# Splitting a multiplication of the state-space scan between VectorE and GpSimd in a two-layer Perceiver kernel

### What is the reference?

```python
D_MODEL, D_INNER, D_STATE = (128, 256, 16)
dt, Bm, Cm = jnp.split(x_dbl, [DT_RANK, DT_RANK + D_STATE], axis=-1)
delta = jax.nn.softplus(dt @ dt_proj_w.T + dt_proj_b)
A = -jnp.exp(A_log)
deltaA = jnp.exp(delta[..., None] * A)
deltaBu = delta[..., None] * Bm[:, :, None, :] * u[..., None]
def step(h, inp):
    dA, dBu, Ct = inp
    h = dA * h + dBu
    return (h, jnp.einsum('bdn,bn->bd', h, Ct))
...
y = jnp.transpose(ys, (1, 0, 2)) + u * D
y = y * jax.nn.silu(res)
```

### What was edited?

GpSimd makes the last 128 columns of each half of the drive (of 512), VectorE the first 384. GpSimd reads B from SBUF: ScalarE copies those 128 columns out of the bank into a new tile `b_rows` with two buffers, two steps ahead. VectorE still reads B from PSUM, but now waits for ScalarE's copy, not for the matmul, so that the copy has been made before the bank is filled again. A scan waits for both parts of the drive. GpSimd makes its part of step i+1 ahead of the product of step i.

```diff
+    DCOL = 3 * SBLK // 4
...
+        bs = sb("b_rows", [P, 2, SBLK - DCOL])
...
-            return x.rearrange("p (o f) -> p o f", o=1).to_broadcast([P, 2, SBLK])
+            return x.rearrange("p (o f) -> p o f", o=1).to_broadcast([P, 2, x.shape[1]])
...
+                def b_rows(i):
+
+                    act.wait_ge(s_bm, i + 1)
+                    wait(act, s_dp, i - 1)
+                    act.activation(bs[:, i % 2, :], Bp[:, DCOL:], ACT.Copy).then_inc(s_b, 1)
+
+                b_rows(0)
+                b_rows(1)
                 act.wait_ge(s_z, 1)
                 for i, (k, n) in enumerate(steps):
...
                     act.activation(cs[:, i % 2, :], Cp[:], ACT.Copy).then_inc(s_c, 1)
+                    if i + 2 < NSTEP:
+                        b_rows(i + 2)
...
                 def drive(i):
 
                     k, n = steps[i]
-                    dve.wait_ge(s_bm, i + 1)
+                    dve.wait_ge(s_b, i + 1)
                     wait(dve, s_h, i - 1)
-                    dve.tensor_tensor(dB[:, i % 2], v["du"][:, :, block(k)], both(Bp[:]), ALU.mult).then_inc(s_db, 1)
+                    dve.tensor_tensor(dB[:, i % 2, :, 0:DCOL], v["du"][:, :, k * SBLK:k * SBLK + DCOL],
+                                      both(Bp[:, 0:DCOL]), ALU.mult).then_inc(s_db, 1)
 
                 def scan(i):
 
                     dve.wait_ge(s_da, i + 1)
                     dve.wait_ge(s_db, i + 1)
+                    dve.wait_ge(s_dp, i + 1)
...
+                def drive(i):
+
+                    k, n = steps[i]
+                    pool.wait_ge(s_b, i + 1)
+                    wait(pool, s_h, i - 1)
+                    pool.tensor_tensor(dB[:, i % 2, :, DCOL:], v["du"][:, :, k * SBLK + DCOL:(k + 1) * SBLK],
+                                       both(bs[:, i % 2, :]), ALU.mult).then_inc(s_dp, 1)
+
+                drive(0)
                 for i, (k, n) in enumerate(steps):
+                    if i + 1 < NSTEP:
+                        drive(i + 1)
                     pool.wait_ge(s_c, i + 1)
                     pool.wait_ge(s_h, i + 1)
                     wait(pool, s_y, i - 1)
```

More of the change, by code:

```diff
@@ L1624, in ssm_scan_stage @@
         Yp = ps("y_ps", [P, 2, SBLK])
-        s_bm, s_cm, s_c, s_da, s_db, s_h, s_hc, s_y, s_yu, s_z = (
+        s_bm, s_cm, s_c, s_da, s_db, s_h, s_hc, s_y, s_yu, s_z, s_b, s_dp = (
             sem(n) for n in ("b_ps", "c_ps", "c_rows", "decay", "drive", "states", "states_c", "y_ps", "y_u",
-                             "decay_zero"))
+                             "decay_zero", "b_rows", "drive_pool"))
         steps = [(k, n) for k in range(NBK) for n in range(NS)]
```

### What did one profiled run look like?

How to read it: one execution, slowest core, us unless ns; L and a number is a source line. 1 busy time by engine, 2 the same in 40 slices (tenths; PEclk the granted TensorE clock), 3 DMA queues, 4 the chain that set the end, 5 groups by cost and what they waited for, 6 DMA issues and landing times. The chain is left out here.

```text
span 1692.0 us, 28348 instructions
## 1 busy us (share of the span) xinstructions
PE 1343.6 (79%) x8131; PEld 1038.2 (61%) x8134; DVE 1125.3 (67%) x2407; ACT 869.9 (51%) x2059; POOL 849.4 (50%) x968
## 2 busy tenths in 40 slices
PE   5999999574883699999999999753877784627994
PEld 4888898363662599999999999411222233324663
DVE  5777775645336476676776676578999995874444
ACT  4777776441322466666666666464545454721221
POOL 4454553322664466665665665403666663023552
PEclk8999999676996799999999999865999997557997
DMA  3222221420112100000000000100000002020113
GB/s 84 61 67 65 66 65 38 101 77 21 44 44 69 45 22 19 18 21 18 20 20 16 20 21 2 33 0 1 0 1 0 0 0 100 1 75 24 37 37 90
DMA packets 91971, 61.07 MB, mean 36 GB/s; under 512 B 13554, under 2 KB 86135, under 8 KB 91888
## 3 DMA queue, kind: packets, MB, share of 16 engines
q1 hardware_dynamic: 86320, 50.60, 10.9%
q0 software_dynamic: 4992, 9.32, 2.1%
q10 hardware_dynamic: 576, 0.13, 0.0%
HBM read 43.19 MB, written 17.73 MB: 36 GB/s over the span
## 5 line engine op out<-in xcount | busy, mean ns | idle before, releaser
L633 POOL TENSOR_TENSOR x_probs<-x_probs,x_recip_den 128x578 f32<-128x578 f32 (+1 forms) x192 | 213.6, 1112 | 226.2 <-DVE x_recip_den L541 226.2
L1748 POOL TENSOR_TENSOR ss_states_c<-ss_states,ss_c_rows 128x1024 f32<-128x1024 f32 x64 | 151.3, 2365 | 96.3 <-DVE ss_states L1716 86.2
L1666 PE MATMUL ss_y_ps<-ss_states_c,all_ident 128*128 128x512 f32 x256 | 137.3, 662 | 44.5 <-POOL ss_states_c L1748 35.5
L310 PE MATMUL x_probs_T_ps<-all_ident,x_probs 128*96 128x128 f32 (+2 forms) x1152 | 159.8, 275 | 11.7 <-POOL x_probs L633 4.8
L424 ACT ACTIVATE x_probs_T_hi<-x_probs_T_ps 97x768 fp32r<-97x768 f32 x128 | 103.9, 811 | 101.6 <-PE x_probs_T_ps L310 101.6
L560 DVE TENSOR_TENSOR x_probs_T_lo<-x_probs_T_ps,x_probs_T_hi 97x768 fp32r<-97x768 f32 x128 | 122.5, 957 | 48.8 <-ACT x_probs_T_hi L424 46.2
L310 PEld LDWEIGHTS x_probs_T_ps<-all_ident,x_probs 128*96 128x96 f32 (+2 forms) x1152 | 134.6, 137 | 26.8 <-issue 12.0
L1716 DVE TENSOR_TENSOR_SCAN ss_states<-ss_decay,ss_drive 128x1024 f32<-128x1024 f32 x64 | 146.0, 2282 | 0.0
L415 ACT ACTIVATE x_probs<-x_scores,x_neg_max 128x289 f32<-128x289 f32 x256 | 125.8, 500 | 4.5 <-DVE x_neg_max L534 3.0
L323 PE MATMUL x_values_ps<-x_probs_T_hi,x_ctx_rows_hi 96*128 96x256 f32 (+1 forms) x384 | 119.1, 310 | 1.2 <-DVE x_probs_T_lo L560 0.8
L275 PE MATMUL x_keys_T_ps<-all_QT,all_M 128*128 (+1 forms) x768 | 109.7, 289 | 13.0 <-PEq L735 6.6
(11 more groups left out here) (427 smaller groups left out, 3600.7 us busy)
## 6 DMA issues: line engine op xcount, KB each, us to landing
x_ctx_rows<-in_ctx SPq DMA_DIRECT2D x64, 96.0 KB
kv_a<-x_normed_rows SPq DMA_DIRECT2D x64, 96.0 KB
x_ctx_rows<-kv_a SPq DMA_DIRECT2D x64, 96.0 KB
moe1w_w_in_T<-in_moe_w_in_T SPq DMA_DIRECT2D x8, 512.0 KB, 6.9
x_ctx_rows<-in_ctx SPq DMA_DIRECT2D x64, 32.5 KB
kv_b<-x_normed_rows SPq DMA_DIRECT2D x64, 32.5 KB
x_ctx_rows<-kv_b SPq DMA_DIRECT2D x64, 32.5 KB
moe0w_w_in_T<-in_moe_w_in_T SPq DMA_DIRECT2D x8, 256.0 KB, 3.8
```

The costliest lines, as they stand in the source:

```text
L310: last = pe.transpose(Tp[0:rows[c], o // 512, o % 512:o % 512 + P], Pr[:, par(j), r, cols[c]:cols[c] + rows[c]], w["ident"][:])
L633: pool.tensor_tensor(Pr[:, par(j)], Pr[:, par(j)], RD[:, par(j), :].rearrange("p (r o) -> p r o", o=1).to_broadcast([P, 2, KEYS]), ALU.mul ...
L1666: last = pe.matmul(Yp[:, h, :], w["ident"][:], HC[:, i % 2, h, :], start=(n == 0), stop=(n == NS - 1))
L1748: pool.tensor_tensor(HC[:, i % 2], H[:, i % 2], both(cs[:, i % 2, :]), ALU.mult).then_inc(s_hc, 1)
```

### What were the times without the change?

| | |
|---|---|
| time, median of 3 runs (lowest to highest) | 1691.99 us (1688.39 to 1700.39) |
| the profiled execution: its own time, its span | 1693.84 us, 1692.0 us |
| mean granted TensorE clock, as a share of full speed | 0.888 |
| busy over the span: TensorE, VectorE, ScalarE, GpSimd | 1343.6, 1125.3, 869.9, 849.4 us |
| scans: first start, last start | 1168.8, 1399.0 us |

### What was predicted before the run?

The prediction took VectorE to set the pace, with drive and scan making a 3.52 us step. Saving 17 us, less 4 for the gate multiply and 2 for the clock, gave 11 us less: 1681 us, range 1670 to 1696.

### Faster or slower?

Run time went down by 0.5%.

| | before | after |
|---|---|---|
| time, median (20 runs each) | 1693.53 us | 1684.53 us |
| ratio, 95% interval | | 0.995 (0.9939 to 0.9962) |
| span of the profiled execution | 1692.0 us | 1681.9 us |
| busy: VectorE, ScalarE, GpSimd | 1125.3, 869.9, 849.4 us | 1110.6, 875.7, 892.5 us |
| mean granted TensorE clock | 0.888 | 0.884 |

What follows compares the result with a forecast made beforehand.

Steps and rivals of the forecast that it cites:

- class (within 1%): Whole kernel: time change within 1% given chance 0.67, against 0.23 for faster and 0.10 for slower by over 1%.
- main term: Undisturbed steps: VectorE loses 256 of 1,024 drive columns, step 3.52 to 3.25 us, 64 steps save 17 us.
- terms of what is given back: Losses set against the saving: about 4 us for the gate multiply and about 2 us where the clock falls.
- gate term: Once a block GpSimd's 2.3 us gate multiply precedes a piece of drive: scan 1.2 us late, three times, about 4 us.
- GpSimd had the room: Each step on GpSimd: product plus the 0.73 us piece of drive need about 3.05 us, fitting under 3.25.
- ScalarE has room for a short copy: Each step on ScalarE: the copy of B rows fits; no cost for it in the forecast's sum.
- its rival: Copy ahead of decay, waiting for B matmul, and GpSimd's piece stretch steps 0.1 us over 3.52: 1698 us; no separate chance.
- The clock: Where the granted clock falls, VectorE isn't alone in setting the pace: about 2 us of the saving lost.

### Why the forecast held, and which of its terms were off

The forecast was 1681 us, 11 us under the kernel before (17 saved, 6 given back); measured were 1684.5 us, 9 us less (ratio 0.995, 0.9939 to 0.9962). Direction, size and class (within 1%) came out, and the main term did by its mechanism. The terms of what is given back were partly the wrong ones: 6 us were forecast and the trace shows 5.6 (16.7 us of shorter steps, a stage 11.1 us shorter), but 1.8 of these are at the start of the stage, which the forecast's sum didn't hold at all, and its gate term was too large. That the two agree so well is luck.

**The main cause: VectorE sets the step, and its step got shorter.** The forecast was a step of 3.25 us, 0.27 us less, 64 times. Between 64 scans there are 63 steps, and 63 of 0.265 us are 16.7. In the timeline drives start 3.26 us apart where they started 3.52 apart: the drive went from 1221 to 954 ns, 1.04 ns for each of the 256 columns taken away, and scan and product stayed as long as they were. With VectorE's drive cut to three quarters and the rest neither made nor copied, the kernel took 1676.25 us, ratio 0.9902 (0.9867 to 0.9937): the saving by itself is 1.0%, about the forecast 17 us.

**GpSimd had the room, but no more.** The forecast took 0.73 us for GpSimd's piece of the drive (256 columns), from a 96x256 multiply of the same kernel; it took 741 ns. The Trainium skill, GPSIMD Engine Reference, section Elementwise, has 4497 ns on GpSimd against 2293 ns on VectorE for an addition of 2,048 columns; this trace agrees, with 4509 ns for GpSimd's multiply of that width and 2291 ns for VectorE's. Product and piece leave 0.2 us of a step idle, where 1.16 us were.

**The step that was off: "ScalarE has room for a short copy".** It has, in busy time (277 ns each), but the copy also has a place in two queues, and the forecast priced that only in its rival. It stands ahead of ScalarE's decay, and it waits for TensorE's B matmul. At the start, table load and first decay come behind two copies: the first scan starts 5.79 us after the stage's memset in place of 3.99. The table load took 1.28 us; the Trainium skill, ScalarE: Activation LUTs, section What ACT_TABLE_LOAD costs, gives about 1283 ns for it, and the trace agrees. Before the change it ran while TensorE and VectorE made the first B and drive, now it ran when they were done. Behind a border between two blocks of 16 steps the way from the B matmul's start to the scan is 1.90 us with the copy and 1.30 us without copy and piece. With the copy alone added to the kernel before, it took 1695.12 us (ratio 1.003, 1.0008 to 1.0052); with the copy alone taken out of the changed kernel, 1678.0 us (0.9911, 0.9884 to 0.9939) against 0.995. The later first scan is shown: it comes 5.8 to 6.1 us after the memset in every run with the copy and 3.5 to 4.0 in every run without it. How the 8 us between the whole change and VectorE's shorter drive by itself divide is known less well. By the ratios the copy is 0.004, some 6.5 us, with intervals of 2 to 5 us to each side. By the traces of the stage it is 3.9 us: 2.3 at the start, 0.7 in the first steps behind it and 0.9 at the three borders. So the copy is probably the larger part, and that isn't shown beyond the noise.

**The gate multiply: the mechanism is real, at its place it hides.** GpSimd multiplies a finished block by the gate once a block, now ahead of a piece of drive that a scan waits for. The forecast gave this 1.2 us at each of three borders, about 4 us. Moved to the tenth step of a block, away from all other waits, it held up each of three scans by 1.47 us, in the way that was argued. At its own place behind the border scans waited for GpSimd's piece 0.5 us in all, as VectorE waited for the copied B rows there anyway. With the copy left out the gate's delay came into view: behind the first border one scan then waited 0.82 us for GpSimd's piece, where the same scan of the changed kernel waited 0.23 us. With the gate left out the kernel took 1681.35 us (0.9934, 0.9908 to 0.996), which doesn't tell 1 us from 4. The copy's delay and the gate's aren't to be added: with TensorE's adding up moved behind the B matmul the wait for B behind the border went, and the kernel still took 1689.59 us (0.9984), because product, gate and piece on GpSimd were then late, and a scan started 7.1 us after the one before.

**The clock.** The forecast took off 2 us because VectorE isn't alone in setting the pace where the clock falls. It fell at all three inner borders of both kernels, where TensorE waits for VectorE to finish a block and then adds up at the lower level. There the shorter drive gains nothing: the scan behind the first border started 4.51 us after the one before with VectorE's drive cut to three quarters and nothing else changed, and 4.52 in the kernel before. That is one step's saving of 0.265 us lost at each border, by estimate 0.8 us in all, so the term is right in kind and too large. The stretches of 2 us behind one border, before and after (length, busy us of PE, PEld, DVE, ACT, POOL, then granted clock, DMA share, GB/s):

```profile
1292.00:1294.00 2.00, 1.65 (x2) 0.84 (x3) 2.00 (x3) 0.31 (x1) 1.49 (x1) 0.50 0.01 4
1294.00:1296.00 2.00, 2.00 (x4) 0.58 (x3) 1.63 (x1) 0.00 (x0) 0.00 (x0) 0.65 0.00 0
1296.00:1298.00 2.00, 2.00 (x6) 0.73 (x5) 1.48 (x2) 1.71 (x3) 2.00 (x1) 1.00 0.00 0
```

```profile
1288.00:1290.00 2.00, 2.00 (x3) 0.67 (x2) 2.00 (x2) 0.00 (x0) 1.20 (x2) 0.50 0.00 0
...
1292.00:1294.00 2.00, 2.00 (x3) 0.84 (x3) 1.13 (x2) 1.65 (x4) 2.00 (x2) 0.50 0.00 0
1294.00:1296.00 2.00, 2.00 (x4) 0.39 (x2) 2.00 (x1) 0.30 (x1) 2.00 (x2) 0.50 0.00 0
1296.00:1298.00 2.00, 2.00 (x6) 1.04 (x6) 0.77 (x2) 0.96 (x3) 2.00 (x3) 0.83 0.00 0
```

In this one the lower level (0.50, 1.2 GHz) lasted some 3 us before and some 10 after. But each of the two executions has one such long stretch behind its three borders and two short ones (before, it is the third border), 17 us of lower clock in all in both, so its length doesn't explain the 3.8 us given back between scans. What a fall costs shows where it stayed out: with the gate at the tenth step, TensorE stood 2.67 us at the second border, the clock stayed at 1.00, and the next scan started 3.42 us after the one before. With the gate left out and the clock at 0.50 it took 5.08 and 4.87 us at two borders. So, by this one border, the copy's wait is mostly a wait for a B matmul that the lower clock makes late.

### What carries over to other kernels?

Moving a share of a pace-setting engine's work pays by the columns moved in the undisturbed steps only. Price the feeding copy by where it stands, what it waits for and what waits behind it, and not by its busy time. Look at the start of a stage and at its rare steps by themselves, since an engine that had 0.2 us left in a step of 3.26 turned an extra operation of 2.4 us into a delay of 1.47 us where no other wait covered it. Delays that lie side by side don't add, so taking one away alone may bring nothing.

### What did the runs show of the hardware?

GpSimd working during nearly all of VectorE's time did not slow it: the scan's mean was 2282 ns before and 2284 after, though GpSimd's busy time in the same 20 us rose from 13.30 to 18.75. The Trainium skill, GPSIMD Engine Reference, section Key points, expects contention for VectorE operations with two SBUF inputs or in a two-port mode; scan and drive each read one operand from PSUM here, and the trace agrees that nothing is lost.

A pause of TensorE of 2.4 to 3.0 us, waiting for VectorE at a border, was followed by the lower clock at 20 of 21 borders (seven kernels, three inner borders each), so that the adding up of one step took 3.4 to 3.8 us in place of 1.98. At one, after 2.67 us, the clock stayed at 1.00. What made the difference there isn't shown.
